# Half-height mask products in the attention, and a second scatter of six transfers a step

### What does this kernel compute?

```python
x = x + 0.5 * ffn(layernorm(x))     # 64 experts of width 64, top 8 of 64 by grouped gating, and a shared one
x = x + attention(layernorm(x))     # 16 heads of 64, causal
x = x + 0.5 * ffn(layernorm(x))     # the same weights as the first

# attention, for each sequence b and head h
logits = jnp.einsum('bhmk,bhnk->bhmn', Q, Kt) / 8
logits = jnp.where(tril, logits, -inf)
weights = softmax(logits)
y = einsum('bhmn,bhnv->bhmv', weights, V) projected by P_o and summed over h
```

### Which lines change?

The identity and the mask are laid out again, on the upper and the lower 64 partitions each, in two parts of 64 rows. Each head's mask is added by two products of 64 rows on the half of the array that the head's scores use, where one product of 128 rows added it; a step has eight mask products instead of four. The scatter in the attention takes six transfers a step instead of four, so that 90 instead of 60 are issued there and 38 instead of 68 in the second feed-forward. The constants are built by more and smaller selects at the start.

```diff
@@ attention
-GATHER_STEP, ADD_LAG = 3, 4
+GATHER_STEP, SCATTER_STEP, ADD_LAG = 3, 6, 4
...
-                for h in range(2):
-                    diagonal = scores[pair][h][:, :].rearrange("p (a n) -> p a n", a=2)[:, :, 0:P]
-                    mm = nc.tensor.matmul(diagonal, w["ident_b"][:, :], w["mask"][:, :], start=False, stop=True)
+                for part in range(2):
+                    for h in range(2):
+                        side_rows = slice(h * HD, (h + 1) * HD)
+                        diagonal = scores[pair][h][:, :].rearrange("p (a n) -> p a n", a=2)[:, :, 0:P]
+                        mm = nc.tensor.matmul(diagonal, w["ident_b"][side_rows, part, :], w["mask"][side_rows, part, :],
+                                              start=False, stop=(part == 1))
                 mm.then_inc(scores_done, 1)
...
                 if k >= A_DISPATCH:
-                    dispatch(k - A_DISPATCH, spaced=False)
+                    m = SCATTER_STEP * (k - A_DISPATCH)
+                    dispatch(range(m, m + SCATTER_STEP), spaced=False)
@@ ffn_second
-            for i in range(dispatched, 2 * SPARSE * CT):
-                if i == dispatched + 3:
-                    rstd_of(in_dense[0])
-                dispatch(i)
+            dispatch(range(dispatched, dispatched + 12))
+            rstd_of(in_dense[0])
+            dispatch(range(dispatched + 12, TOPK * SPARSE * CT))
@@ router, dispatch
-        def dispatch(i, spaced=True):
-            tile, half = divmod(i, 2)
-            k, t = divmod(tile, CT)
-            if t == 0 and half == 0:
-                pool.wait_ge(idx_done, k + 1)
-            for j in HALVES[half]:
+        def dispatch(lists, spaced=True):
+            for i in lists:
+                tile, j = divmod(i, TOPK)
+                k, t = divmod(tile, CT)
+                if t == 0 and j == 0:
+                    pool.wait_ge(idx_done, k + 1)
                 nc.gpsimd.indirect_dma_start(
...
@@ macaron
-        w["ident_b"], w["mask"] = sb("ident_b", [P, P], BF16), sb("mask", [P, 2 * P], BF16)
+        w["ident_b"], w["mask"] = sb("ident_b", [P, 2, P], BF16), sb("mask", [P, 2, 2 * P], BF16)
```

More of the change, by code:

```diff
@@ L201, in count @@
             pe.wait_ge(route_step, steps_before(order, last + 1))
-            pe.wait_ge(w["padded"], 1)
+            pe.wait_ge(w["padded"], 4)
             take_misc(count_read, 1)
@@ L392, in plan @@
             elif i == 2:
-                dve.wait_ge(w["padded"], 1)
+                dve.wait_ge(w["padded"], 4)
                 ins = V.tensor_copy(scan[:, 0, PAD:], b.cnt_p[:, :])
@@ L1841, in _ @@
             nc.gpsimd.iota(w["tile_i"][:, :], [[P, CT]], base=0, channel_multiplier=CHUNK).then_inc(const_step, 1)
-            nc.gpsimd.memset(w["mask"][:, :], 0.0).then_inc(const_step, 1)
-            nc.gpsimd.memset(w["ident_b"][:, :], 0.0).then_inc(const_step, 1)
+            nc.gpsimd.memset(w["mask"][:, :, :], 0.0).then_inc(const_step, 1)
+            nc.gpsimd.memset(w["ident_b"][:, :, :], 0.0).then_inc(const_step, 1)
             pool.wait_ge(const_step, 9)
             nc.gpsimd.affine_select(out=w["before"][:, :], in_=w["before"][:, :], compare_op=ALU.is_gt, fill=0.0,
-                                    base=0, pattern=[[1, P]], channel_multiplier=-1)
@@ L1847, in _ @@
[L1847 to L1853, removed]
+                                    base=0, pattern=[[1, P]], channel_multiplier=-1).then_inc(const_step, 1)
@@ new lines, in _ @@
+            nc.gpsimd.tensor_copy(w["tile_no"][:, :], w["tile_i"][:, :]).then_inc(const_step, 1)
+            pool.wait_ge(const_step, 11)
+            done = 11
+            for side in range(2):
+                for part in range(2):
+                    mask = w["mask"][side * HD:(side + 1) * HD, part, :].rearrange("p (a b) -> p a b", a=2)
+                    nc.gpsimd.affine_select(out=mask, in_=mask, compare_op=ALU.is_ge, fill=MASKED, base=part * HD,
+                                            pattern=[[0, 2], [-1, P]], channel_multiplier=1).then_inc(const_step, 1)
+                    pool.wait_ge(const_step, done + 1)
+                    ident = w["ident_b"][side * HD:(side + 1) * HD, part, :]
+                    nc.gpsimd.affine_select(out=ident, in_=ident, compare_op=ALU.not_equal, fill=1.0, base=part * HD,
+                                            pattern=[[-1, P]], channel_multiplier=1)\
+                        .then_inc(w["padded"], 1)
+                    done += 1
+                    pool.wait_ge(w["padded"], 2 * side + part + 1)
@@ L1860, in _ @@
                     pool.wait_ge(zeroed, 16 * len(CLEAR_AT))
-                dispatch(i)
+                dispatch(range(4 * i, 4 * i + 4))
             copy_high = qd.on_gpsimd(pool)
@@ L2164, in macaron @@
             attention(nc, w, x_all, banks, psum, rows, b, mix_rows, y_rows, first, second, gathered, added)
-        ffn_second(nc, w, x_all, psum, b, mix_rows, x_rows, y_rows, second, out_v, tiles // (SEQ // P) * (H // 4) - A_DISPATCH,
+        ffn_second(nc, w, x_all, psum, b, mix_rows, x_rows, y_rows, second, out_v, SCATTER_STEP * (tiles // (SEQ // P) * (H // 4) - A_DISPATCH),
                    gathered, added)
```

### What does the profiler show before the change?

How to read it: one execution, slowest core, us unless ns; L and a number is a source line. 1 busy time by engine, 2 the same in 40 slices (tenths; PEclk the granted TensorE clock), 3 DMA queues, 4 the chain that set the end, 5 groups by cost and what they waited for, 6 DMA issues and landing times. The chain is left out here.

```text
span 1766.1 us, 27350 instructions
## 1 busy us (share of the span) xinstructions
PE 1583.3 (90%) x8683; PEld 1001.1 (57%) x8683; DVE 1169.2 (66%) x3354; ACT 769.4 (44%) x2105; POOL 722.7 (41%) x1123
## 2 busy tenths in 40 slices
PE   5899999999998888888888996829998999999999
PEld 2344444448886666666666674617544787444443
DVE  4788888663544767777777785516586674668665
ACT  2333232224545666666666674517422454223222
POOL 1000488882214332333232104260388222878840
PEclk9999999999998998889888898869999899999999
DMA  9998455545871000000000000010345686665752
GB/s 188 215 262 241 112 136 142 133 105 156 224 198 29 18 24 17 19 19 21 17 19 18 7 5 26 20 45 1 83 122 142 169 225 184 136 147 132 153 135 60
DMA packets 202043, 181.31 MB, mean 103 GB/s; under 512 B 39408, under 2 KB 154288, under 8 KB 201904
## 3 DMA queue, kind: packets, MB, share of 16 engines
q1 hardware_dynamic: 175056, 132.34, 31.3%
q0 software_dynamic: 16384, 33.59, 6.7%
q10 hardware_dynamic: 10464, 13.63, 2.3%
HBM read 121.83 MB, written 57.67 MB: 102 GB/s over the span
## 5 line engine op out<-in xcount | busy, mean ns | idle before, releaser
L868 ACT ACTIVATE f_hid<-banks 128x512 f32<-128x512 f32 (+1 forms) x264 | 157.6, 597 | 511.2 <-PE banks L828 450.6
L488 POOL DMA_INDIRECT x_rows<-r_xk,r_idx x256 | 264.2, 1032 | 175.6 <-POOLq L1055 79.5
L840 PE MATMUL banks<-f_hid,wd 128*128 128x512 f32 x528 | 272.6, 600 | 11.6 <-DVE f_hid L903 11.6
L824 PE MATMUL banks<-r_xT_d,gu 128*128 128x512 f32 x528 | 277.8, 608 | 4.8 <-DMA wd<-in_L_ffn_We_down 3.2
L890 DVE TENSOR_TENSOR f_hid<-banks,f_hid 128x512 f32<-128x512 f32 (+1 forms) x264 | 181.7, 688 | 151.2 <-ACT f_hid L868 137.2
L828 PE MATMUL banks<-r_xT_d,gu 128*128 128x512 f32 x528 | 273.8, 601 | 0.0
L903 DVE TENSOR_TENSOR f_hid<-f_mix_wide,f_hid 128x512 f32<-128x512 f32 x256 | 175.9, 687 | 27.8 <-DMA f_mix_wide<-mix_rows 25.3
L840 PEld LDWEIGHTS banks<-f_hid,wd 128*128 128x128 f32 x528 | 99.1, 191 | 145.1 <-issue 121.4
L1386 ACT COPY a_probT<-banks 128x512 f32<-128x512 f32 x192 | 106.7, 587 | 159.9 <-PE banks L1249 105.6
L828 PEld LDWEIGHTS banks<-r_xT_d,gu 128*128 128x128 f32 x528 | 101.4, 192 | 130.9 <-issue 127.5
L1228 PE MATMUL banks<-a_kT,a_qT 64*128 64x128 f32 (+1 forms) x1024 | 135.5, 389 | 42.8 <-issue 42.8
(11 more groups left out here) (243 smaller groups left out, 2940.4 us busy)
## 6 DMA issues: line engine op xcount, KB each, us to landing
f_mix_wide<-mix_rows SPq DMA_DIRECT2D x124, 512.0 KB
x_rows<-zero ACTq DMA_DIRECT2D x12, 1024.0 KB, 6.1
f1q_xq<-x_rows SPq DMA_DIRECT2D x48, 256.0 KB, 3.2
y_rows<-f1q_yq SPq DMA_DIRECT2D x48, 256.0 KB, 2.6
f2q_xq<-x_rows SPq DMA_DIRECT2D x48, 256.0 KB, 3.1
y_rows<-f2q_yq SPq DMA_DIRECT2D x48, 256.0 KB, 2.4
x_rows<-r_xk,r_idx POOLq DMA_INDIRECT x256
wd<-in_L_ffn_We_down SPq DMA_DIRECT2D x7, 512.0 KB, 10.8
```

What stands on the lines that cost most here:

```text
L488: nc.gpsimd.indirect_dma_start(x_rows[:, :], bass.IndirectOffsetOnAxis(ap=b.idx[:, f, CT * k + t, j:j + 1], axis=0), b.xk[:, k, t, :], Non ...
L824: nc.tensor.matmul(gate_bank[g % 3][0:rows, :], w["gu"][:, 0, experts, :].rearrange("p e f -> p (e f)"), x, start=True, stop=True)
L840: mm = nc.tensor.matmul(acc[:, :], w["wd"][0:rows, 2 * p, :], d.hid[0:rows, g % HIDS, :], start=(p == 0), stop=(p == PAIRS))
L868: nc.scalar.activation(d.hid[0:rows, g % HIDS, :], gate_bank[g % 3][0:rows, :], ACT.Silu)\
```

### What were the times without the change?

| | before |
|---|---|
| median of 3 runs | 1757.94 us (1757.47 to 1763.99) |
| the profiled execution's own time | 1767.83 us |
| its span | 1766.1 us |
| TensorE busy, matmuls | 1583.3 us (90%) |
| VectorE, ScalarE, GpSimd busy | 1169.2, 769.4, 722.7 us |
| chain that ended last | TensorE 21%, GpSimd 4%, VectorE 2% of the span |
| mask products (L1232) | 256, from 536.8 to 1251.3 us |

### Did it help?

Slower: a run takes 1.8% more time than it did.

The kernel after takes 1792.22 us (median of 8 runs, 1785.99 to 1795.85) against 1759.3 us before (8 runs): ratio 1.0182, 95% interval 1.0161 to 1.0204, 33 us slower. The profiled execution took 1791.49 us, its span is 1789.8 us.

A forecast was written before the change was run, and what follows sets the result against it. The prediction took unspaced scatter bursts in the attention, which hold up the other engines, as decisive: 1757.9 + 38 (30 more transfers) - 8.7 (shorter feed-forward wait), mask 0, gives 1787, shaded to 1784 us, between 1762 and 1800.

The forecast's parts named there:

- What bounds the stretch: Attention: unspaced second-scatter transfers go out in bursts during which the other engines stand; 30 more transfers add 38 us.
- instructions arriving late: Attention, unspaced scatter bursts: TensorE's 21.6 us idle without releaser, read as its instructions arriving late.
- 30 x 1.27 = 38 us of standstill: Attention: bursts of 18, 24 and 48 transfers instead of 12, 16 and 32, each further transfer costing 1.27 us.
- The first microseconds of a burst are free: Attention: the old bursts already contain the free first microseconds, so all 38 us of added issue time counts as standstill.
- the strongest way to the other side: Attention: standstill fixed per burst, so 38 us vanish, 8.7 us stay won, mask may save 13 us: 1736 us.
- Part of the longest burst may be hidden: Attention, longest scatter burst: some standstill may be hidden, so the sum of 1787 us was shaded to 1784.
- The return of at most 8.7 us: Second feed-forward: scatter ends 44 us earlier, but TensorE waits for scattered rows only 8.7 us; the rest falls off the path.
- The mask at 0, within 13 us: Attention scores: four half-height mask products keep the time of two full-height ones; 0, within 0.1 us for each of 128 scores.

### Why was the prediction right, and where its steps missed?

**What bounds the stretch: right.** The prediction said that unspaced scatter transfers in the attention hold the other engines up, so that 30 more of them cost time there, while the second feed-forward can give little back. With the scatter put back to four transfers a step, and the mask products left as changed, the kernel took 1762.7 us against 1759.2 us before; with the scatter alone changed it took 1787.7 us. So the main cause is the further 30 scatter transfers issued in the attention: 28.5 of the 33 us. With no transfer at all in the attention, its last part took 142.7 us, where it takes 206.9 us before and 250.6 us after: the scatter alone makes the standstills.

**Why the engines stand, "instructions arriving late": wrong.** The prediction read TensorE's idle of 21.6 us at the end of the longest burst, for which the profile names no releaser, in this way. What arrives late is the semaphore updates with which TensorE tells the other engines that its products are done: in the longest burst they are recorded up to 28.9 us after the products in the kernel before and up to 44.8 us in the kernel after, and at most 0.03 us after them where nothing is scattered. ScalarE and VectorE start within 0.1 us of the update, and TensorE then waits for them. From 1182 to 1226 us of the kernel after no packet ran on the queues that bring instructions, and both engines had taken up work again at 1225.7 us; so the arrival of a block of instructions did not end that standstill.

**30 x 1.27 = 38 us of standstill: too small by nearly 6 us.** The last part of the attention grew by 43.7 us in the profiles. TensorE's idle time in it grew by 38.3 us, which is the 1.27 us for each transfer. The missing term is the clock: in the standstills the granted clock is at the lower level (0.50, that is 1.2 GHz), and what TensorE still does there, and just after, runs at it; its busy time is 5.7 us longer than that of the same instructions with four transfers a step. A transfer added to a burst cost 1.46 us, not 1.27. That the time of an issue came so near the cost is in part luck: with the transfers 1.46 us apart the loss was 0.75 us each, so the loss is not the issue's own time.

**The first microseconds of a burst are free, and its loss goes with its transfers: right.** The time from step 48 to 51, 54 and 60, less that of the run without scatter there, gives the loss of each burst (read at VectorE's first scaling of the scores' maxima in each of these steps). Before, bursts of 12, 16 and 32 transfers lost 10.8, 14.9 and 38.5 us, each less than it took to issue them; after, bursts of 18, 24 and 48 lost 19.7, 27.3 and 60.7 us. So the strongest way to the other side, a fixed cost for each burst and a time of 1736 us, fell: three bursts before and after, and 64 against 108 us.

**"Part of the longest burst may be hidden": wrong.** The prediction took 3 us off its sum of 1787 us for this. Of the 16 transfers added to the longest burst nothing was hidden: they take 20 us to issue and cost 22 us. That burst, from 1157.96 us on, stopped VectorE from 1169.7 to 1225.6 us, 7 us beyond the burst's end. The measured 1792.2 us lies above the sum.

**The return of at most 8.7 us: right in kind.** TensorE's wait for the scattered rows, 8.7 us before, is gone after. The stretch behind the attention shrank by 13.0 us in the profiles, of which 8.7 us is this wait and 4.3 us is shorter busy time of TensorE on as many instructions (in the profile before, the granted clock is 0.50 from 1372 to 1376 us, where the wait ends). In the profile of the changed mask with four transfers a step the wait was 10.2 us and the stretch 9.1 us longer than after, with TensorE busy no longer, so that only the wait is sure. In the second feed-forward the scatter itself ended earlier by 30 transfers of 1.47 us, and the rest of that fell off the path as forecast, since TensorE works on the dense chunk until then.

**The mask at 0, within 13 us: right, a little on the costly side.** Alone it measured 1.003 times the time before (1.0008 to 1.0051), some 1 to 9 us, which no stretch of the profiles locates. In an undisturbed step the four half-height products take 0.39 us like the two of full height; a wait of TensorE's weight load of 0.33 us ahead of the mask has become one of 0.21 us behind it. The Trainium skill, TensorEngine Tiling (Array Packing), Key Properties, says that changing the tiling mode drains TensorE; the trace agrees, since the change only moved from one side of the mask to the other, and the gaps moved with it.

**What stays open.** It is the transfers that hold TensorE's updates up, and not the bytes: with half a row for each, at half the bytes, the kernel took 1790.4 us, against 1792.2 us with whole rows. How closely they are issued matters, and is not all: a small memset behind each brought the kernel to 1755.1 us, and holding GpSimd to six transfers a step of the others to 1741.7 us, but the 90 transfers still cost the attention 67 and 59 us over the 142.7 us without them, with updates up to 11 and 6 us late. The Trainium skill, SBUF — State Buffer, section "Who interferes with whom", has GpSimd and VectorE lock each other out of a shared port, and says of ScalarE and TensorE that they never wait on anyone there. The trace shows no such wait in the standstills: ScalarE and VectorE start within 0.1 us of the update, and VectorE is busy for 100.0 us in the last part of the attention with 90 transfers and for 99.7 us with none. What in a transfer delays TensorE's updates, the writing of the descriptors or its completion, and why those of ScalarE and VectorE come on time, was not tried.

### What carries over to other kernels?

Before more work is handed to an engine that looks idle, look at what the others do while it works: GpSimd was free in the attention, but each transfer that it issued there cost the other engines about a microsecond, and the wait that it was to shorten was only 8.7 us long. A queue of issues that no wait ties to the other engines' steps runs ahead and collects into bursts; one wait a step took 51 us off the same work. The busy share of an engine, or of the DMA, does not show such a loss; the idle time of the others beside it does. Where a profile names no releaser for a wait, the recorded times of the semaphore it waits for tell whether the engine or the signal was late.

### What did the runs show of the hardware?

Back-to-back indirect transfers of GpSimd, one every 1.27 us, 128 rows each, at a DMA share of 16%, delayed the semaphore updates of TensorE by up to 44.8 us (28.9 us in the kernel before), in their order; those of ScalarE and VectorE came within 0.02 us all the while. The last of the late ones came 7 us after the last issue. At half the bytes the time was the same. With the same transfers 1.46 us apart the updates came up to 11 us late and the loss was 0.75 us a transfer instead of 1.20, and in groups of six up to 6 us late and 0.66 us.
